# Two cross-attention and expert layers on eight cores: fused key products issued in pairs, and the last layer's self-attention steps re-ordered

## The chip, the cores and the metric

One Trainium2 chip, all 8 cores. Each core holds 4 of the 32 batches of 128 tokens, and all cores run the same program without exchanging anything. The metric is the device time of the slowest core, in microseconds (us).

## The reference, cut to what matters

Four stages follow one another, each adding to `x` (32 x 128 tokens x 128 features):

```
x = x + xattn(layernorm(x), ctx_768, L0 weights)   # 16 heads of 64, context of 77 tokens x 96
x = x + ffn0(layernorm(x))    # 16 experts of 64, groups, top 4, sigmoid router; shared 256; relu^2
x = x + xattn(layernorm(x), ctx_768, L1 weights)   # the same form, other weights
x = x + ffn1(layernorm(x))
def ffn1(x):                                       # B 4 at a time, H 128, D 512, 8 experts
    q, k, v = x @ Wq + bq, x @ Wk + bk, x @ Wv + bv
    a = softmax(q @ k.T / sqrt(128)) @ v @ Wo + bo
    x = x + a
    gates = softmax(x @ Wg + bg)
    hmid = relu(x @ W1[e] + b1[e])
    return x + sum_e gates[e] * (hmid @ W2[e] + b2[e])
```

All is float32, with outputs of full float32 quality.

## The kernel before

The program is written engine by engine: each engine has its own list of instructions in a fixed order, and semaphores tie the lists together. Nothing schedules at run time, so an engine that waits holds everything behind it in its list. The order in each list is written out by hand, and that order is what the change edits. The engines are TensorE (PE), VectorE (DVE), ScalarE (ACT), GpSimd (POOL) and the sync engine, which issues the DMAs.

**Precision.** Most products are three matmuls (`split3`, L80 to L82): a rounded high part and the remainder of each operand (hi*hi, hi*lo, lo*hi). The high part is a copy by ACT, and the remainder (`_lo`) is a subtraction by DVE or POOL. Some small products and all transposes are float32 matmuls.

**x0, x1: cross-attention of layer 0 and 1.** Queries and keys are fused per head: `f = wk_head.T @ wq_head` (96 x 128), so that `keys = f.T @ context` and the scores are `tokens @ keys`. In layer 0 `fused_pair` (L471) issues the two heads of a 128-row chunk one after the other, the even head in array rows 0 to 63 and the odd head in rows 64 to 127. In layer 1 `fused(L, q, b)` (L484) issues the products of one parity, all in the same array rows, as eight float32 matmul records a call; layer 1 has four such calls where layer 0 has two calls of sixteen. An item is half the heads of one batch, 8 items per layer. Slot k of the loop (`slot`) does, on PE: `weights_T(k-2)` (transposes of the softmax weights, L540), `scores(k)`, a fill, `attended(k-2)` (L560, values by weights), `projected(b)` (L590, the output projection of a batch whose items are done), another fill. ACT does the exponentials and copies the transposed weights and the heads' results (`attended`) out of PSUM; DVE does maxima, subtraction and sums; POOL normalises (L1921). The fills hold the work of the stage after.

**f0: the first expert stage.** The second pair of batches is normalised (`moments(1,1)`, `rstds` on POOL, `normalise(1,1)` L1455), transposed (`f0_tokens_T`), and split (`f0_tokens_lo` L1571, L1573). Then come the gate logits (L712), ten up-projections `f0_up` with `relu` and square, and on DVE the `router` (L1595 to L1646, a chain of some 30 small instructions). Between its steps DVE takes turns at remainders of layer 1's keys (`keys_lo`, L1532). When the router is done, PE transposes the gate weights (`f0_weight_T`, L729), DVE copies them (L1673), PE spreads them over rows (`f0_spread` L741), DVE multiplies (L1679), and the down-projections follow. `values(1, n)` (layer 1's value products) and `keys_ahead(p)` sit between them on PE.

**f1: the second expert stage.** Tokens are handled in two pairs of batches (0 and 1). Pair 0's self-attention is begun in the last slots of x1 (`f1_tokens_T` L868, `f1_qk`, `f1_v` L892, `f1_scores` L900, softmax on DVE, `f1_weights_T` L906, `f1_attended` L913, `f1_hidden_T` L919), finished in `f1_start`, and then `f1` runs 32 `f1_up` and 32 `f1_down` steps with pair 1's self-attention between the first of them. `keep_f1_clock` (L1004) issues matmuls whose results nobody reads.

PSUM has 8 banks. A bank is free again only when its reader is done, which is the reason for most waits.

Of the kernel before, what the change touches and what calls it, by code (L numbers as in the profile page):

```python
# [23 lines left out]
P = 128  # L24
BANK = 512
NB = 32 // CORES
PAIR = 2
# [68 lines left out]
def attended_on_act(L, j):  # L96

    return j < 2 if L == 0 else j != ITEMS - 2
# [71 lines left out]
def network(nc, a, out):  # L170
    with ExitStack() as ctx:
# [166 lines left out]

        def pair_ps(b):

            return ps[:, b * BANK:(b + 2) * BANK].rearrange("p (h c) -> p h c", h=2)[:, :, 0:KW].rearrange("p h (b k) -> p h b k", b=NB)
# [76 lines left out]
        def _(pe):  # L418
# [44 lines left out]
            def fused_pair(half, b):  # L463

                pe.wait_ge(K["wqT_sb"], half + 1)
                pe.wait_ge(K["wkT_sb"], half + 1)
# [8 lines left out]

            def fused(L, q, b):

                half, odd = q // 2, q % 2
                r = slice(DH * odd, DH * (odd + 1))
                pe.wait_ge(K["wqT_sb"], 2 * L + half + 1)  # L480
                pe.wait_ge(K["wkT_sb"], 2 * L + half + 1)
                for i in range(HALF):
                    m = HALF * half + i
                    last = T.matmul(bank(b, CD, P, i * P), wkT[r, m * CD:(m + 1) * CD], wqT[r, m * P:(m + 1) * P], start=True, stop=True)  # L484
                last.then_inc(K["f_psum"], 1)
# [78 lines left out]
            def projected(L, b, halves=(0, 1)):  # L564
# [10 lines left out]
                pe.wait_ge(S["oT_sb"], second_half(b) + 1 if 1 in halves or WO_BANK[b] == 6 else second_half(b) - 1)  # L575
# [12 lines left out]
            def projected_half(L, b, half):  # L588
                for c in range(HALF * half, HALF * (half + 1)):
                    last = T.matmul(bank(WO_BANK[b], P, P), oT[:, c, b % PAIR], wo[L][:, c * P:(c + 1) * P], start=c == 0, stop=c == NCH - 1)  # L590
                if half == 1:
                    last.then_inc(X[L]["wo_psum"], 1)

            def slot(L, k, fill):
# [7 lines left out]
                if k == ITEMS + 1:  # L602

                    projected(L, 2, (0,))
                if 2 <= k < ITEMS + 2:
                    attended(L, k - 2)
                for b in WO_SLOTS.get(k, ()):
                    projected(L, b, (1,) if b == 2 else (0, 1))
# [50 lines left out]
            def x0_fill(k, ahead):  # L659
# [30 lines left out]
                if k == 9:  # L690
                    fused(1, 0, 0)
# [95 lines left out]
            def f0():  # L787
                f0_tokens_T(0)
                fused(1, 1, 1)
                fused(1, 2, 2)  # L790
                keys_ahead(0)
                f0_tokens_T(1)
                fused(1, 3, 3)
                f0_logits()
                for i in range(CF - 1):
                    f0_up(i)
                    if i < 3:
                        keys_ahead(i + 1)
# [4 lines left out]
                pe.wait_ge(F["relu"], CF - 1)  # L803
                values(1, 2, values_bank(1, 2))
# [3 lines left out]
                f0_spread(CS + 1)  # L808
                for i in range(CS):
# [15 lines left out]
            def x1_fill(k, ahead):  # L825
# [12 lines left out]
                if ahead:  # L838
                    if k == 8:
                        f1_tokens_T(0)  # L840
# [1203 lines left out]
```

## Time and profile before

| | |
|---|---|
| time, median of 3 runs | 203.54 us (202.86, 203.54, 221.4) |
| the profiled execution, its own time | 203.95 us |
| its span, first to last instruction, slowest core (core 1) | 202.1 us (cores 200.8 to 202.1) |
| outside the span | 1.9 us |
| granted TensorE clock, core 1 | 0.997 |
| busy: PE, DVE, ACT, POOL | 95%, 76%, 65%, 37% |

All times of the trace are microseconds from the start of core 1's span. A matmul's recorded duration runs on into the next one's, so the cost of a group of matmuls is read from its start to the start of the next group. The stages lie at about 24 to 65 (x0), 65 to 97 (f0), 97 to 142 (x1, with the start of f1 in it from 132) and 144 to 200 (f1).

### The profile page before, as it was taken

The page shows a single profiled execution, that of the slowest core. Times are in us where ns is not written, and L with a number is a line of the kernel's source. Part 1 is how long each engine was busy: PE and PEld are TensorE (multiplying, and loading weights), DVE is VectorE, ACT ScalarE, POOL GpSimd, SP SyncE. Part 2 cuts the span into 40 slices and gives each one's busy share as a digit, 9 for nine tenths or more (in the row PEclk, how much of TensorE's full clock was granted, in tenths as well). Part 3 has the DMA queues.
Part 4 walks back from the last instruction along what each step waited for, and adds up shares of the span by engine and source line. Part 5 has one row for each costly group of instructions (what it writes and reads, how often), then busy time and mean ns, then how long its engine had stood idle before and what let it go on. Part 6 is the DMA issues. An engine that isn't in the chain of part 4 may idle for free.

```text
span 202.1 us, 3863 instructions; the slowest of 8 cores (200.8 to 202.1 us)
## 1 busy us (share of the span) xinstructions
PE 191.8 (95%) x1372; PEld 156.5 (77%) x1372; DVE 153.2 (76%) x325; ACT 131.7 (65%) x254; POOL 74.2 (37%) x95
## 2 busy tenths in 40 slices
PE   7798999999999998999999999999999999999994
PEld 2476867789989895665876889888898979887773
DVE  0177898687784899887788786774587888999984
ACT  2157787665570679684758886566399789966630
POOL 0010285255240103544409977585200015432220
PEclk9999999999999999999999999999999999999998
DMA  5987585000023000000033302303403008200001
GB/s 86 228 191 179 111 230 152 0 2 5 0 104 107 0 3 0 0 0 2 9 74 110 101 28 81 103 6 104 107 0 100 10 8 214 94 0 2 0 0 52
DMA packets 16565, 13.15 MB, mean 65 GB/s; under 512 B 3625, under 2 KB 14451, under 8 KB 16419
## 3 DMA queue, kind: packets, MB, share of 16 engines
q1 hardware_dynamic: 16547, 12.91, 24.5%
q8 instruction: 11, 0.18, 0.4%
q14 instruction: 7, 0.06, 0.1%
HBM read 12.63 MB, written 0.28 MB: 64 GB/s over the span
## 4 chain that ended last, share of the span: by engine, by line
PE 71%; DVE 12%; ACT 7%; DMA 3%; issue 2%; POOL 1%; SPq 1%; DVEq 0%
PE banks L80 15%; PE banks L81 12%; PE banks L82 12%; PE banks L590 7%; PE banks L560 7%; PE banks L540 6%; DMA ctx_raw<-in_ctx 3%; PE banks L484 2%; DVE kp_l L1532 1%; PE banks L651 1%; ACT x_prob L1123 1%; DVE x_prob L1482 1%; DVE f_w_l L1698 1%; DVE x_mx L1475 1%; ACT kp_h L1114 1%
## 5 line engine op out<-in xcount | busy, mean ns | idle before, releaser
L1921 POOL TENSOR_TENSOR x_prob<-x_prob,x_ri 128x308 f32<-128x308 f32 x32 | 21.7, 699 | 27.7 <-DVE x_ri L1490 27.6
L1341 ACT ACTIVATE f_h<-banks,f_cols 128x256 f32<-128x256 f32 (+1 forms) x48 | 24.5, 547 | 6.6 <-PE banks L82 5.4
L1777 DVE TENSOR_TENSOR f_hl<-f_h,f_hh 128x512 fp32r<-128x512 f32 x32 | 22.7, 721 | 2.7 <-ACT f_hh L1348 2.1
L2006 POOL TENSOR_TENSOR f_acc<-f_acc,f_part 128x256 f32<-128x256 f32 (+1 forms) x10 | 11.4, 1138 | 34.8 <-ACT f_acc L1394 19.1
L80 PE MATMUL banks<-f_hh,f_w_h 128*128 128x256 f32 (+1 forms) x58 | 20.5, 353 | 1.0 <-POOL f_hl L1953 0.4
L1129 ACT COPY x_pT<-banks 77x512 f32<-77x512 f32 x32 | 17.2, 581 | 6.6 <-PE banks L540 6.4
L80 PE MATMUL banks<-xh,f_w_h 128*128 128x256 f32 (+1 forms) x58 | 20.3, 351 | 0.6 <-ACT f_h L1207 0.4
L81 PE MATMUL banks<-xl,f_w_h 128*128 128x256 f32 (+1 forms) x58 | 19.3, 333 | 0.0
L81 PE MATMUL banks<-f_hl,f_w_h 128*128 128x256 f32 (+1 forms) x58 | 19.3, 332 | 0.0
L82 PE MATMUL banks<-f_hh,f_w_l 128*128 128x256 f32 (+1 forms) x58 | 19.2, 331 | 0.0
L82 PE MATMUL banks<-xh,f_w_l 128*128 128x256 f32 (+1 forms) x58 | 19.2, 331 | 0.0
L540 PE MATMUL banks<-ident,x_prob 128*77 128x128 f32 x128 | 18.0, 277 | 0.5 <-POOL x_prob L1921 0.5
L560 PE MATMUL banks<-x_pT,v 77*64 77x128 f32 x256 | 17.5, 279 | 0.4 <-ACT x_pT L1129 0.4
L540 PEld LDWEIGHTS banks<-ident,x_prob 128*77 128x77 f32 x128 | 14.4, 147 | 3.7 <-POOL x_prob L1921 3.4
L560 PEld LDWEIGHTS banks<-x_pT,v 77*64 77x64 f32 x256 | 13.6, 136 | 4.1 <-ACT x_pT L1129 1.9
L590 PE MATMUL banks<-wo,x_oT 128*128 128x128 f32 x128 | 16.5, 280 | 0.0
L1488 DVE TENSOR_REDUCE x_rs<-x_prob 128x8 f32<-128x616 f32 x16 | 12.6, 789 | 4.8 <-ACT x_prob L1123 4.7
L590 PEld LDWEIGHTS banks<-wo,x_oT 128*128 128x128 f32 x128 | 15.1, 192 | 1.0 <-issue 1.0
L80 PEld LDWEIGHTS banks<-f_hh,f_w_h 128*128 128x128 f32 x58 | 10.9, 188 | 6.2 <-issue 2.0
L1475 DVE TENSOR_REDUCE x_mx<-banks 128x8 f32<-128x616 f32 x16 | 12.5, 781 | 2.7 <-PE banks L82 2.7
L1123 ACT ACTIVATE x_prob<-x_prob 128x616 f32<-128x616 f32 x16 | 11.5, 719 | 4.5 <-DVE x_prob L1482 4.2
L1532 DVE TENSOR_TENSOR kp_l<-banks,kp_h 128x616 fp32r<-128x616 f32 x16 | 12.6, 789 | 2.4 <-ACT kp_h L1114 2.3
(235 smaller groups left out, 489.6 us busy)
## 6 DMA issues: line engine op xcount, KB each, us to landing
raw<-in_L_ffn_W SPq DMA_DIRECT2D x8, 512.0 KB, 4.7
wo<-in_L_xattn_Wo SPq DMA_DIRECT2D x2, 512.0 KB, 8.6
f_gb<-gates_by_expert SPq DMA_DIRECT2D x2, 512.0 KB, 5.8
f_gb<-gates_by_expert SPq DMA_DIRECT2D x1, 1024.0 KB, 8.9
raw<-in_L_xattn_Wv SPq DMA_DIRECT2D x2, 384.0 KB, 6.2
raw<-in_L_xattn_Wq SPq DMA_DIRECT2D x2, 256.0 KB, 6.4
f_h<-in_L_ffn_up_w SPq DMA_DIRECT2D x1, 512.0 KB, 10.4
f_h<-in_L_ffn_down_w SPq DMA_DIRECT2D x1, 512.0 KB, 7.5
```

The lines of the kernel that those rows point to most:

```text
L80: pe.matmul(out, a_hi, b_hi, start=first, stop=False)
L81: pe.matmul(out, a_hi, b_lo, start=False, stop=False)
L82: return pe.matmul(out, a_lo, b_hi, start=False, stop=last)
L540: last = T.transpose(bank(4 + odd, NK, P, m * P), prob[:, j % 3, HALF * odd + m], ident[:])
L560: last = T.matmul(ps[DH * odd:DH * (odd + 1), at:at + P], v[:, b, h * DH:(h + 1) * DH], pT[:, j % 2, HALF * odd + m], start=True, stop=True)
L590: last = T.matmul(bank(WO_BANK[b], P, P), oT[:, c, b % PAIR], wo[L][:, c * P:(c + 1) * P], start=c == 0, stop=c == NCH - 1)
L1129: S_.copy(pT[:, j % 2, HALF * odd:HALF * (odd + 1)].rearrange("k m t -> k (m t)"), bank(4 + odd, NK, BANK)).then_inc(X[L]["t_sb"], 1)
L1341: last = S_.activation(h1[:, s % RING1, hs], bank(s % 2, P, hs.stop - hs.start, hs.start), ACT.Relu, bias=cols[:, c:c + 1])
L1475: x_steps[L].link(V.tensor_reduce(mx[:, j % 2].rearrange("p (o m) -> p o m", o=2), sim_ps(j), AX_X, ALU.max))
L1532: V.tensor_tensor(pair_sb(kp_l, p), pair_ps(b), pair_sb(kp_h, p).bitcast(F32), ALU.subtract).then_inc(K["kp_lo"], 1)
L1777: V.tensor_tensor(hl1[:, b], h1[:, b], hh1[:, b].bitcast(F32), ALU.subtract).then_inc(M["h_lo"], 1)
L1921: G.tensor_tensor(prob[:, j % 3, hs], prob[:, j % 3, hs], ri[:, j % 2, hs].unsqueeze(2).broadcast_to([P, HALF, NK]), ALU.mult).then_inc(X[ ...
```

## The change

1. **Fused products of layer 1.** `fused(1, q, b)` on PE is removed, and `fused_pair(L, half, b)` issues even and odd heads in turn. `fused_pair(1, 0, 0)` stands at the end of slot 9 (16 records in place of 8), `fused_pair(1, 1, 2)` in f0 (16 in place of 24).
2. **f0.** On DVE `normalise(1, 1)` goes ahead of `f0_tokens_lo(0)`, and `f0_tokens_lo(1)` ahead of `fused_lo(1, 2, 2)`. ACT's `fused(1, 3, 3)` goes ahead of `f0_tokens(1)`. PE gets two unread matmuls of 512 columns (`keep_clock(2, 4)`) ahead of the logits. `keys_ahead(1..3)` and their high parts move one up-projection later, and the first `keys_lo` moves from ahead of the router into it. Gates ahead of values: `f0_weight_T`, the last `f0_up` and two spreads go ahead of `values(1, 2)`, and the copy of the transposed gates goes ahead of `low(0)` on DVE.
3. **x1, slot 6.** `projected(1, 1)` goes ahead of `attended(1, 4)` on PE. ACT does `exps(1, 6)` ahead of the copy of `attended(4)`, and copies `attended(6)` too, which was DVE's.
4. **Slots 7 and 8, f1_start.** `normalise(3, 0)` goes ahead of item 7's maxima. `f1_tokens_T(0)` goes from slot 8 to the end of slot 7, `f1_qk(0)` and `f1_scores(0)` ahead of `attended(6)`, and `f1_v(0)` behind `weights_T(7)`. Softmax of pair 0 and `f1_weights_T(0)` move forward, `f1_hidden_T(0)` goes ahead of the last half projection, and batch 3's projection uses bank 4. `w_hi(7)`, the rounding of a piece of expert weights, moves back. `keep_f1_clock(6)` becomes `keep_f1_clock(1)`.
5. **f1.** `f1_tokens_T(1)` goes behind `f1_up(2)` and `f1_qk(1)` behind `f1_down(0)`. On ACT `f1_tokens(1)` and its second copy go behind `relu(2)`. On DVE `f1_lo(0)` goes ahead of `f1_tokens_lo(1)`.

The core of the diff:

```diff
             def f0():
                 f0_tokens_T(0)
-                fused(1, 1, 1)
-                fused(1, 2, 2)
+                fused_pair(1, 1, 2)
                 keys_ahead(0)
                 f0_tokens_T(1)
-                fused(1, 3, 3)
+                pe.wait_ge(F["xT_sb"], 1)
+                keep_clock(2, 4)
                 f0_logits()
                 for i in range(CF - 1):
                     f0_up(i)
-                    if i < 3:
-                        keys_ahead(i + 1)
+                    if 0 < i < 4:
+                        keys_ahead(i)
...
-                pe.wait_ge(F["relu"], CF - 1)
-                values(1, 2, values_bank(1, 2))
                 f0_weight_T()
                 f0_up(CF - 1)
                 f0_spread(CS)
                 f0_spread(CS + 1)
+                pe.wait_ge(F["relu"], CF - 1)
+                values(1, 2, values_bank(1, 2))
...
+                if (L, k) == (1, 6):
+                    projected(1, 1)
                 if 2 <= k < ITEMS + 2:
                     attended(L, k - 2)
...
                     if k == 8:
-                        f1_tokens_T(0)
+                        f1_qk(0)
                         projected(1, 2, (0,))
+                        f1_scores(0)
...
-                if k == 8:
-                    f1_qk(0)
-                    f1_v(0)
+                if k == 7:
+                    f1_tokens_T(0)
...
             def f1_start():
 
                 weights_T(1, ITEMS - 1)
-                f1_scores(0)
-                attended(1, ITEMS - 1)
+                f1_v(0)
                 projected(1, 2, (1,))
                 f1_weights_T(0)
+                attended(1, ITEMS - 1)
+                f1_attended(0)
                 projected(1, 3, (0,))
-                f1_attended(0)
+                f1_hidden_T(0)
                 projected(1, 3, (1,))
-                f1_hidden_T(0)
-                keep_f1_clock(6)
+                keep_f1_clock(1)
...
                 f1_up(0)
                 f1_logits(0)
                 f1_up(1)
+                f1_up(2)
                 f1_tokens_T(1)
-                f1_up(2)
+                f1_down(0)
                 f1_qk(1)
-                f1_down(0)
                 f1_v(1)
...
(DVE, f0)
                 fused_lo(1, 0, 0)
+                normalise(1, 1)
                 f0_tokens_lo(0)
-                normalise(1, 1)
                 fused_lo(1, 1, 1)
+                f0_tokens_lo(1)
                 fused_lo(1, 2, 2)
-                f0_tokens_lo(1)
                 fused_lo(1, 3, 3)
...
(ACT, slots of x1, ahead of the heads' copy)
+                if k == 7:
+                    f1_tokens(0)
+                if k == 8:
+                    f1_tokens_sb(0)
+                    f1_queries(0)
+                    f1_exps(0)
...
(ACT, f1)
                 f1_relu(0)
-                f1_tokens(1)
                 f1_hi(0)
                 f1_relu(1)
-                f1_tokens_sb(1)
                 f1_gate_exps(0)
                 f1_relu(2)
+                f1_tokens(1)
+                f1_tokens_sb(1)
```

## Rows read from the trace of the kernel before

**Rows 1.** The page: granted TensorE clock in 40 slices, 9 is full

```profile
PEclk9999999999999999999999999999999999999998
```

**Rows 2.** Windows: stretch, length, busy by engine with counts, clock, DMA

```profile
76.00:84.00 8.00, 7.44 (x32) 4.79 (x31) 6.71 (x26) 7.51 (x14) 3.32 (x4) 1.00 0.00 0
...
131.00:144.00 13.00, 12.64 (x111) 10.96 (x112) 7.92 (x22) 7.70 (x17) 7.99 (x10) 1.00 0.30 75
...
165.00:195.00 30.00, 29.90 (x163) 25.21 (x163) 28.71 (x42) 23.59 (x41) 11.38 (x10) 1.00 0.19 53
```

**Rows 3.** Timeline of PE: start, duration; fused products and what follows

```profile
9.45 1.12 PE L471 MATMUL banks<-x_wqT,x_wkT 64*96 64x128 f32 x16
10.50 1.25 PE L425 MATMUL banks<-xT 128*128 128x512 bf16 x5
...
64.81 1.11 PE L484 MATMUL banks<-x_wqT,x_wkT 64*96 64x128 f32 x8
65.85 0.44 PE L706 MATMUL banks<-ident,xn 128*128 128x128 f32 x2
66.22 1.63 PE L484 MATMUL banks<-x_wqT,x_wkT 64*96 64x128 f32 x16
67.78 0.41 PE L80 MATMUL banks<-cT_h,fused_h 96*128 96x308 f32 x1
```

**Rows 4.** Timeline of DVE, opening of f0, up to the router's first instruction

```profile
70.81 0.69 DVE L1528 TENSOR_TENSOR fused_l<-banks,fused_h 96x512 fp32r<-96x512 f32 x1 [0.49 <-ACT fused_h L1110]
...
71.42 0.79 DVE L1532 TENSOR_TENSOR kp_l<-banks,kp_h 128x616 fp32r<-128x616 f32 x1
...
72.12 0.18 DVE L1595 TENSOR_SCALAR f_ex<-f_ex 128x64 f32<-128x64 f32 x1
```

**Rows 5.** Timeline of PE, DVE and POOL between the router's end and the weighting

```profile
81.89 0.23 DVE L1646 TENSOR_TENSOR x_oT<-f_cw,x_oT 128x64 fp32r<-128x64 f32 x1
...
82.63 1.14 DVE L1667 TENSOR_TENSOR f_hl<-f_h,f_hh 128x512 fp32r<-128x512 f32 x1 [0.52 <-ACT f_hh L1215]
...
83.19 1.49 POOL L1959 TENSOR_TENSOR x_oT<-x_oT 128x512 f32<-128x512 f32 x1
83.38 0.60 PE L729 MATMUL banks<-ident,x_oT 128*80 128x128 f32 x4
...
84.02 0.69 DVE L1673 CAST f_cwT<-banks 80x512 fp32r<-80x512 f32 x1 [0.24 <-PE banks L729]
...
84.63 0.68 DVE L1667 TENSOR_TENSOR f_hl<-f_h,f_hh 128x512 fp32r<-128x512 f32 x1
...
85.30 1.28 DVE L1679 TENSOR_TENSOR f_h<-f_h,banks 128x512 f32<-128x512 f32 x2
```

**Rows 6.** Timeline of x1's slots 6 to 8, all engines

```profile
125.95 2.05 PE L590 MATMUL banks<-wo,x_oT 128*128 128x128 f32 x16
...
129.66 1.09 PE L560 MATMUL banks<-x_pT,v 77*64 77x128 f32 x16
...
131.57 0.72 ACT L1123 ACTIVATE x_prob<-x_prob 128x616 f32<-128x616 f32 x1 [0.19 <-DVE x_prob L1482]
...
134.39 0.39 PE L80 MATMUL banks<-xh,f_qk_h 128*128 128x256 f32 x1
...
136.53 0.61 PE L900 MATMUL banks<-f_kT,f_qT 128*128 128x128 f32 x4
```

**Rows 7.** Timeline, the end of x1 and the opening of f1

```profile
142.32 1.62 PE L1004 MATMUL banks<-f_w_h 128*128 128x512 f32 x6
142.39 0.29 DVE L1500 TENSOR_TENSOR x<-x,banks 128x128 f32<-128x128 f32 x1 [0.47 <-PE banks L590]
...
143.89 0.36 PE L80 MATMUL banks<-xh,f_w_h 128*128 128x256 f32 x1
...
147.19 0.36 PE L80 MATMUL banks<-xh,f_qk_h 128*128 128x256 f32 x1 [0.25 <-issue]
...
149.91 0.61 PE L900 MATMUL banks<-f_kT,f_qT 128*128 128x128 f32 x4
```

More of the change, by code:

```diff
@@ L96, in attended_on_act @@
 def attended_on_act(L, j):
-    return j < 2 if L == 0 else j != ITEMS - 2
+    return L == 1 or j < 2
 def second_half(b):
@@ L337, in network, with wo_ps @@
         WO_SLOTS = {5: (0,), 6: (1,), 9: (2, 3)}
+        def wo_ps(L, b):
+            return bank(4, P, P) if (L, b) == (1, 3) else bank(WO_BANK[b], P, P)
         def pair_ps(b):
@@ L474, in fused_pair @@
                             last.then_inc(K["f_psum"], 1)
[L476 to L485, printed above, removed]
             def keys(L, p, b):
@@ L588, in projected_half, with projected_part @@
             def projected_half(L, b, half):
-                for c in range(HALF * half, HALF * (half + 1)):
-                    last = T.matmul(bank(WO_BANK[b], P, P), oT[:, c, b % PAIR], wo[L][:, c * P:(c + 1) * P], start=c == 0, stop=c == NCH - 1)
-                if half == 1:
+                projected_part(L, b, HALF * half, HALF * (half + 1))
+            def projected_part(L, b, c0, c1):
+                for c in range(c0, c1):
+                    last = T.matmul(wo_ps(L, b), oT[:, c, b % PAIR], wo[L][:, c * P:(c + 1) * P], start=c == 0, stop=c == NCH - 1)
+                if c1 == NCH:
                     last.then_inc(X[L]["wo_psum"], 1)
@@ L690, in x0_fill @@
                 if k == 9:
-                    fused(1, 0, 0)
+                    fused_pair(1, 0, 0)
                 if k == 8:
@@ L1143, in slot @@
                     weights_T(1, 0, (0,))
+                if (L, k) == (1, 6):
+                    exps(L, k)
                 if 2 <= k < ITEMS + 2 and attended_on_act(L, k - 2):
@@ L1147, in slot @@
                     values(0, VALUES[0][2, False], 7)
-                if k < ITEMS:
+                if k < ITEMS and (L, k) != (1, 6):
                     exps(L, k)
@@ L1223, in f0 @@
                 fused(1, 2, 2)
+                fused(1, 3, 3)
                 f0_tokens(1)
                 keys_ahead(0)
-                fused(1, 3, 3)
                 f0_sigmoids()
@@ L1229, in f0 @@
                     f0_relu(i)
-                    if i < 3:
-                        keys_ahead(i + 1)
+                    if 0 < i < 4:
+                        keys_ahead(i)
                     if i not in SQ_ON_POOL:
@@ L1509, in slot @@
                     keys_lo(1, 7, KEYS1_BANK[7])
+                if (L, k) == (1, 7):
+                    normalise(3, 0)
                 if k < ITEMS:
@@ L1783, in x1_fill @@
                     if k == 7:
-                        normalise(3, 0)
+                        f1_tokens_lo(0)
                     if k == 8:
-                        f1_tokens_lo(0)
+                        f1_keys()
+                        f1_maxima(0)
                     return
```

44 lines of the change are left out of this document (19 added, 25 removed).

## The prediction

> **What bounds the kernel now.** I read the page first: PE is busy for 95% of the span (the table above) at a full granted clock [rows 1]. That is not the end of it, since recorded matmuls overlap one another, so I cut the span into stages. In f1 PE is saturated, 29.90 us of 30 in the stretch 165 to 195 [rows 2]: there only matmul work counts, and whatever starts that stream earlier is won, if the stream doesn't then wait inside. In f0 it is not so. Between 76 and 84 ACT is busy 7.51 of 8 us and DVE 6.71 [rows 2], and the next stage waits for a chain on DVE: normalise, split, router, gate copy, weighting. So I asked of every edit which engine's list is the last to arrive at two points: the first weighting in f0 (DVE, 85.30 [rows 5]) and the first up-projection of f1 (PE, 143.89 [rows 7]), and then whether f1's opening keeps what it is given.
>
> **The change part by part.**
>
> *Fused products.* Sixteen records issued in alternating rows take 10.50 - 9.45 = 1.05 us. In the layer-1 form eight take 65.85 - 64.81 = 1.04, sixteen (two calls) 67.78 - 66.22 = 1.56, and the fourth call is like the first [rows 3]. So 3.64 us of PE become two times 1.05 = 2.10, 1.54 less. In slot 9 sixteen take the time of eight, so nothing downstream moves there. The whole 1.54 falls in f0's opening: 0.5 ahead of `keys_ahead(0)`, 1.04 ahead of the logits. The two new unread matmuls take back about 2 x 0.26 (six such span 143.89 - 142.32 = 1.57 [rows 7]), leaving 1.0 us. PE is not what the router waits for, though.
>
> *f0, DVE.* DVE's list has one hole before the router, 0.49 us of waiting for ACT's last fused copy [rows 4]. With the products ready a microsecond sooner this hole closes. The moves of `normalise` and `f0_tokens_lo(1)` change the order, not the sum. The first `keys_lo` took 72.12 - 71.42 = 0.70 ahead of the router; now it runs inside it, where there is room for it in DVE's list but not in time. So the router starts 0.49 + 0.70 earlier and takes 0.70 longer: it ends **0.49 earlier**. What is late next: PE's `keys_ahead(2)` needs the bank that the first `keys_lo` frees. That remainder now comes after the router's first eight or so steps, so I reckon with a PE wait near 0.9 us there and a similar hole in ACT's list behind it. ACT is the busiest engine of that stretch [rows 2]; the up-projections then end only 0.3 to 0.5 earlier in place of 1.0. I take 0.4 off for f0 up to the router's end. Bounds: 1.0 off (the PE figure, if ACT has no hole) and 0.3 on (if the hole costs more than PE's head start).
>
> *f0, gates ahead of values.* Before, the router ends at 82.12 (81.89 + 0.23), and DVE then waits 0.52, does `low(0)` (1.14), waits 0.24, copies the gates (0.69), does `low(1)` (0.68), and weights at 85.30: 3.18 us in all [rows 5]. PE's transposes stood behind three value matmuls and began at 83.38, 1.26 after the router's end. Now they begin at once; from their start to the copy's start are 84.02 - 83.38 = 0.64, plus about 0.15 for the semaphore. So DVE waits 0.8, copies 0.69, and does two remainders of 0.68, or one of 0.68 and one of 1.14. Sum 2.85 to 3.31 against 3.18: **0.3 off to 0.1 on**, I take 0. The gate copy is some 1 us earlier, but the weighting sits behind the same two remainders; the move helps PE (spreads) and not DVE. The displaced value matmuls (0.7 us) go beside them, where PE has room.
>
> The long `low(0)`, 1.14 us, ran while POOL had squares, one of them of 1.49 us from 83.19 to 84.68; the same form took 0.68 from 84.63 on, behind it [rows 5]. The Trainium skill, page "SBUF — State Buffer", says that VectorE with two SBUF inputs and GpSimd share one port pair as an exclusive lock held for a whole instruction, which speaks against this move: the delayed `low(0)` now falls on the second, longest square. By that rule the sum would be 3.31, by an undisturbed `low(0)` 2.85.
>
> *Slots 6 to 8.* In slot 6 PE's list merely swaps; the projection took 125.95 to about 127.9 [rows 6] and now starts ahead of item 4's heads' product, which takes 1.05 between starts, so at 124.9; batch 1's update, statistics and normalisation come 1.05 earlier. The heads' product of item 4 follows and slot 7 starts as before. So `f1_tokens_T(0)` can go behind `attended(5)`, at 129.66 + 1.09 = 130.75 [rows 6], and, a copy by ACT and a subtraction by DVE later, `f1_qk(0)` at about 132.25, against 134.39 [rows 6]. But ACT now does pair 0's tokens and the heads' copy ahead of `exps(7)`: that moves from 131.57 to about 132.3 [rows 6]. Behind it are queued the two copies for `weights_T(6)`, the second token copy and the queries, four instructions of 0.4 to 0.5 us; they end near 134.9, and `f1_scores(0)` goes at 134.95 against 136.53 [rows 6]. PE, with nothing it may do in between, idles about 0.9 us there and holds `attended(6)`, from about 133.4 to 135.4. The rest of PE's list up to `f1_up(0)` is the list of before, shuffled. From 131.0 to 144.0 it was busy 12.64 us [rows 2]. Without five of the six unread matmuls (5 x 0.26 = 1.3), without the token transposes that now precede it (0.3) and without the 0.1 of `f1_up(0)` that lies in the window, 10.9 are left; overlapping records overstate that by some 0.3, so 10.6. `weights_T(6)` starts at 131.05, and the waits are 0.3 ahead of `f1_qk(0)`, 0.9 ahead of the scores and 0.3 ahead of `attended(7)`, whose weights ACT copies behind `w_hi(7)`: 131.05 + 10.6 + 1.5 = **143.15 for the first up-projection, 0.74 earlier**. The five unread matmuls are 1.3 of that, so the re-ordering by itself costs 0.6. DVE's token remainder, whose transposes went out a microsecond earlier, is just in time. Bounds: 1.3 earlier if ACT's copies catch up, 0 if not.
>
> *f1's opening.* Pair 1 gets no such gift. Its last projection half now stands behind `f1_hidden_T(0)`: x is updated at 143.1 in place of 142.39 [rows 7], 0.7 later, and its normalisation with it (145.9). Its tokens on ACT stand behind `relu(2)`, which ends near 147.1; DVE's remainder follows, and `f1_qk(1)` goes at 148.0 against 147.19 [rows 7]. PE has `f1_down(0)` at 146.6 (its remainder waits behind the normalisation on DVE) and idles about 0.5 ahead of it and 0.7 behind it. The values and `f1_up(3)` follow, and `f1_scores(1)` stands at 149.95 against 149.91 [rows 7]. By that point both kernels have done the same matmuls, so **the 0.74 is spent**. I put f1 at 0.1 later, for the semaphores, with bounds of 0.7 earlier (nothing spent) and 0.7 later (ACT's order costs twice what I count).
>
> *Sum.* f0 -0.4 and 0, f1 +0.1: -0.3 us. Against the profiled execution's own 203.95 (span 202.1 and 1.9 around it), which lies 0.4 above the median, that is 203.65; on the median of 203.54 it is **203.2**. Everything else, slots 0 to 5 and f1 behind the scores, is unchanged work.
>
> **The rivals.**
>
> - *PE's head start is kept.* ACT shows no hole in f0 and the pair-1 chain has slack: f0 -1.0 (as the products and fillers give), f1 -0.7. Sum -1.7: 201.8. For it: PE's share of 95%, and the small wait before `f1_qk(1)` of only 0.25 [rows 7]. Against it: DVE's list is the later one in f0. Chance 0.22.
> - *The port takes f0's gain.* `low(0)` and `low(1)` both run beside POOL squares, 1.14 each: the stretch is 0.8 + 0.69 + 2.28 = 3.77, 0.6 more than 3.18. Sum -0.4 + 0.6 + 0.1 = +0.3: 203.8. For it: the two long rows [rows 5]; against it: `low(1)` at 84.63 was not stretched. It is the lock of the Trainium skill's "SBUF — State Buffer" at its fullest. Chance 0.12.
> - *Slower: the tokens of pair 1 on ACT.* If `relu(2)` ends later than 147.9 (its up-projection waits for `relu(0)`'s bank, and `relu(0)` for the hidden-state copies ahead of it), `f1_qk(1)`, values, scores and softmax of pair 1 all slide, and `f1_down` behind them. Each 0.1 beyond is 0.1 on the end; at 0.9 with f0 at 0 the time is 204.4. It decides from `f1_qk(1)` later than about 148.3. For it: ACT's list in x1's end is already behind by 0.7 by my count. Chance 0.13.
> - *The clock.* Five unread matmuls are gone, and PE gets waits of 0.5 to 0.9 us near 134, 146 and 147. All of [rows 1] is at the 2.4 GHz level, with waits of that size in it. If the grant fell to 1.2 GHz for three microseconds of work, those take three more: 206.2. Chance 0.03.
>
> **How the numbers follow.** The forecast, a gain between 0 and 0.9, has 0.5. The range reaches from the first rival (201.8, less a little for scatter of the median) to beyond the third: 201.6 to 204.7. Two per cent of this time is 4.1 us, about what a measurement of this kernel can tell from no change; only the clock, or a deadlock-like wait that I don't see, reaches that, so within 2% has 0.95.
>
> **What would show it.** Right: fused products in two groups of 1.05 us; router's first instruction near 71.0 and its last near 81.6; the gate copy about a microsecond earlier but the first weighting only 0.2 to 0.6 earlier; PE idle ahead of `f1_scores(0)`; first up-projection of f1 near 0.7 earlier than f0's gain alone gives; `f1_scores(1)` not. Wrong: a first weighting over 0.8 earlier, no PE wait at `keys_ahead(2)`, `f1_qk(1)` that follows `f1_down(0)` without a wait, or a slice of the clock row below 9 in the middle.

## The result, and the profile after

Against the kernel before, the changed one takes **0.9956 of its time (95% interval 0.9939 to 0.9972)**: medians 202.66 and 203.51 us, so 0.9 us faster (0.6 to 1.2 by the interval). The forecast was 203.2. The profiled execution took 202.45 us, its span 200.6 on the slowest core, with a full granted clock on all eight. A few executions of several of these kernels come out near 220 us, with the cores of one die at a lower granted clock; no ratio here counts them.

Two spans can't be laid side by side to a tenth: layer 1's first fused product starts anywhere from 62.7 to 64.8 us in these two traces, depending on core and run. The spread arises as the first loads land: layer 0's first fused product already lies 55.3 to 55.4 us ahead of it on all sixteen cores. Counted from layer 1's first fused product the steps of a kernel agree on all cores to 0.1 us or little more, except where the text names cores that differ. The table holds the start of a step (of its only or last instruction where the step says "last", and for pair 1's steps; otherwise of its first), read on each core and counted from there, as a median of the eight.

| step | before | after | f0 alone | x1, f1 alone | fillers out | fillers back |
|---|---|---|---|---|---|---|
| router, first instruction | 7.31 | 6.28 | 6.28 | 7.31 | 7.31 | 6.28 |
| router, last | 17.07 | 16.75 | 16.75 | 17.08 | 17.08 | 16.75 |
| gate copy | 19.21 | 18.03 | 18.04 | 19.20 | 19.20 | 18.03 |
| first weighting | 20.49 | 19.84 | 19.85 | 20.48 | 20.48 | 19.84 |
| f0, first update of x | 32.35 | 31.86 | 31.85 | 32.33 | 32.32 | 31.84 |
| pair 0's scores | 71.70 | 68.99 | 71.21 | 69.47 | 71.68 | 68.99 |
| last update of x in x1 | 77.56 | 77.02 | 77.07 | 77.50 | 77.54 | 77.02 |
| first relu of f1 | 80.05 | 78.04 | 79.56 | 78.54 | 80.02 | 79.14 |
| pair 1's scores | 85.41 | 84.25 | 84.93 | 84.74 | 85.38 | 85.34 |
| pair 1's hidden transposes | 91.02 | 89.86 | 90.53 | 90.36 | 90.99 | 90.96 |
| pair 1's gate transposes | 97.48 | 96.32 | 97.00 | 97.17 | 97.45 | 97.41 |
| last update of x | 134.66 | 133.51 | 134.16 | 134.33 | 134.60 | 134.59 |

At the end the steps give 1.15 us, inside the interval of the measured time. Of these 0.49 us come from f0 and another 0.66 from x1 and f1. All of it is in place by pair 1's scores (1.16), and f1's saturated stretch hands it on. As before [rows 1, 2], the clock row is full there, and PE is busy for 29.87 of 30 us in that stretch (windows: start and end, length, then busy time and count of PE, weight loads, DVE, ACT, POOL, and the clock; the last two numbers are of the DMA):

```profile
PEclk9999999999999999999999999999999999999999
```

```profile
165.00:195.00 30.00, 29.87 (x157) 24.65 (x156) 28.76 (x42) 22.05 (x38) 11.01 (x10) 1.00 0.18 53
```

The timeline of the changed kernel's slowest core in f0 (start, duration, engine, line; in brackets the idle time before and who ended it), PE first:

```profile
64.44 1.12 PE L475 MATMUL banks<-x_wqT,x_wkT 64*96 64x128 f32 x16
65.49 0.44 PE L705 MATMUL banks<-ident,xn 128*128 128x128 f32 x2
...
65.86 1.12 PE L475 MATMUL banks<-x_wqT,x_wkT 64*96 64x128 f32 x16
...
67.10 0.38 PE L80 MATMUL banks<-cT_h,fused_h 96*128 96x308 f32 x1
...
73.28 0.41 PE L80 MATMUL banks<-cT_h,fused_h 96*128 96x308 f32 x1 [0.30 <-DVE kp_l L1537]
```

Sixteen alternating records take 65.49 - 64.44 = 1.05 us, as those of layer 0 did [rows 3]. The second key product waits 0.30 us for the key remainder (0.29 to 0.31 on the eight cores), where 0.9 was reckoned. Then DVE and POOL at the router's end:

```profile
81.18 0.23 DVE L1651 TENSOR_TENSOR x_oT<-f_cw,x_oT 128x64 fp32r<-128x64 f32 x1
...
81.49 1.04 POOL L1961 TENSOR_TENSOR x_prob<-x_prob 128x512 f32<-128x512 f32 x1 [4.25 <-DVE x_oT L1651]
...
82.46 0.69 DVE L1676 CAST f_cwT<-banks 80x512 fp32r<-80x512 f32 x1 [1.05 <-PE banks L728]
82.48 3.76 POOL L1961 TENSOR_TENSOR x_oT<-x_oT 128x512 f32<-128x512 f32 x2
...
83.07 1.28 DVE L1672 TENSOR_TENSOR f_hl<-f_h,f_hh 128x512 fp32r<-128x512 f32 x2
...
84.27 1.27 DVE L1683 TENSOR_TENSOR f_h<-f_h,banks 128x512 f32<-128x512 f32 x2
...
85.64 1.16 DVE L1672 TENSOR_TENSOR f_hl<-f_h,f_hh 128x512 fp32r<-128x512 f32 x1
```

From 81.41 to 84.27 are 2.86 us, against 3.18 [rows 5]. Both remainders ran undisturbed (1.28 for two). POOL's two squares took 3.76: the first of them 2.77, as it ends 0.90 us behind the second remainder, and the other 1.03. That other one in turn holds DVE's third remainder (1.16 at 85.64, where 0.69 is usual), so not all of the gain at the weighting reaches the update of x.

In the kernel before, the long first remainder of [rows 5] (82.63 to 83.77) belongs to a POOL square that [rows 5] doesn't show, and not to the one from 83.19 on:

```profile
82.19 1.04 POOL L1959 TENSOR_TENSOR x_prob<-x_prob 128x512 f32<-128x512 f32 x1 [3.45 <-DVE x_oT L1646]
83.19 1.49 POOL L1959 TENSOR_TENSOR x_oT<-x_oT 128x512 f32<-128x512 f32 x1
```

The square began first, at 82.19, and ends at 83.23; the remainder ends 0.55 us behind it. The next square, from 83.19, meets the remainder that already runs and ends 0.90 behind that one. So 1.49 is a square that waited, not a long one.

Beside [rows 6, 7] stand the slots and the opening of f1:

```profile
131.07 0.72 ACT L1123 ACTIVATE x_prob<-x_prob 128x616 f32<-128x616 f32 x1
131.47 0.36 PE L80 MATMUL banks<-xh,f_qk_h 128*128 128x256 f32 x1 [0.41 <-issue]
...
131.69 1.05 ACT L1129 COPY x_pT<-banks 77x512 f32<-77x512 f32 x2
...
132.64 0.38 ACT L1300 COPY xT<-banks 128x256 f32<-128x256 f32 x1
...
132.90 0.48 ACT L1306 ACTIVATE f_qT<-banks,f_cols 128x256 f32<-128x256 f32 x1
...
133.44 0.71 PE L900 MATMUL banks<-f_kT,f_qT 128*128 128x128 f32 x4
...
141.19 0.48 PE L1004 MATMUL banks<-f_w_h 128*128 128x512 f32 x1
...
141.47 0.29 DVE L1503 TENSOR_TENSOR x<-x,banks 128x128 f32<-128x128 f32 x1
141.50 0.36 PE L80 MATMUL banks<-xh,f_w_h 128*128 128x256 f32 x1
...
144.71 0.84 ACT L1344 ACTIVATE f_h<-banks,f_cols 128x256 f32<-128x256 f32 x2
...
145.43 0.39 ACT L1295 CAST xh<-banks 128x256 fp32r<-128x256 f32 x1
...
146.37 0.36 PE L80 MATMUL banks<-xh,f_qk_h 128*128 128x256 f32 x1 [0.49 <-issue]
...
148.33 0.65 PE L900 MATMUL banks<-f_kT,f_qT 128*128 128x128 f32 x4
```

ACT's second token copy (132.64) is recorded with 0.38 us, but the queries follow it after 0.26. The first up-projection starts at 141.50. Pair 1's tokens (145.43) stand behind the relu at 144.71, and PE idles 0.49 us in front of `f1_qk(1)` at 146.37.

### The profile page after: what moved, and what is told of

Same layout as the page of the kernel before. It is cut to its first block, busy times and chain, and to the rows that moved or that the text cites. A ratio compares the mean times of both kernels' runs of the same rounds, so it can differ in the third digit from the quotient of the medians.

```text
span 200.6 us, 3856 instructions; the slowest of 8 cores (198.9 to 200.6 us)
## 1 busy us (share of the span) xinstructions
PE 190.1 (95%) x1369; PEld 154.2 (77%) x1369; DVE 153.0 (76%) x324; ACT 132.0 (66%) x255; POOL 75.3 (38%) x95
## 4 chain that ended last, share of the span: by engine, by line
PE 68%; DVE 14%; ACT 9%; DMA 3%; issue 3%; POOL 1%; SPq 1%; ACTq 0%; DVEq 0%
PE banks L80 14%; PE banks L81 11%; PE banks L82 11%; PE banks L553 8%; PE banks L586 7%; PE banks L533 6%; DMA ctx_raw<-in_ctx 3%; DVE kp_l L1537 2%; PE banks L475 2%; ACT x_pT L1129 2%; PE banks L650 1%; ACT kp_h L1114 1%; ACT x_prob L1123 1%; DVE x_prob L1485 1%; DVE f_w_l L1702 1%
## 5 line engine op out<-in xcount | busy, mean ns | idle before, releaser
L1114 ACT CAST kp_h<-banks 128x616 fp32r<-128x616 f32 x16 | 10.8, 675 | 5.6 <-PE banks L82 5.5
```

The lines of the kernel that those rows point to most:

```text
L1114: S_.copy(pair_sb(kp_h, p), pair_ps(b)).then_inc(K["kp_hi"], 1)
```

## The experiments

All times below are counted as in the table, and "end" is the last update of x.

**The two halves.** `f0_alone` is the kernel before with items 1 and 2 of the change, `x1_alone` the kernel before with items 3 to 5.

> The kernel before with only the edits up to the end of f0 (pairs, the order on DVE and ACT, two unread matmuls, gates ahead of values). The forecast: 0.4 us faster than before, all of it there by the first weighting. As the changed kernel's trace stands against before (core medians, counted from layer 1's first fused product, first weighting 0.60 earlier, f0's first update of x 0.50 earlier): 0.5 us faster, ratio 0.9975, and the gain of 0.5 kept to the end. Rival, that what comes early in x1 and f1 waits for something fixed in time (expert weights arriving): first update of x 0.5 earlier but the end less than 0.2 earlier.

> The kernel before with only the edits in slots 6 to 8, f1_start and f1's opening. The forecast said 0.1 us slower (first relu of f1 0.74 earlier, pair 1's scores not earlier). If the two halves of the change simply add, as the changed kernel's trace suggests: first relu of f1 1.0 to 1.1 earlier than before, pair 1's scores 0.15 earlier... counted from f0's first update of x the changed kernel has -1.35 for the first relu, -0.5 for pair 1's scores and -0.5 at the end, so 0.4 to 0.5 us faster, ratio 0.9978. Rival, that the re-ordering only pays because f0 ended sooner: at the end within 0.1 of before.

Measured, as for every kernel below, as the ratio to the kernel before with its 95% interval, and steps as in the table. `f0_alone`: 0.9988 (0.9958 to 1.0017); first weighting 0.64, update of x 0.50 and end 0.50 earlier. `x1_alone`: 0.9946 (0.9923 to 0.9969); pair 1's scores 0.67 earlier, end 0.33. The halves add: 0.48 + 0.67 = 1.15 at the scores, against 1.16. So f0's gain isn't eaten later, and the forecast of nothing for x1 and f1 was the miss. The ratios alone wouldn't say so: they are of the slowest core, whose start varies, and `x1_alone` seems as fast as the whole change. The mean span of all cores over the executions that the ratios count is 200.99 us before, 200.70 for `f0_alone` and 200.54 for `x1_alone`, 0.29 and 0.45 less, which stands nearer to the steps.

Core 7 of `f0_alone` is an exception, and it matters further down: its weighting comes 1.16 us later than on its neighbours, with the same instructions up to there.

```profile
81.43 0.69 DVE L1660 CAST f_cwT<-banks 80x512 fp32r<-80x512 f32 x1 [1.07 <-PE banks L718]
82.03 2.43 DVE L1656 TENSOR_TENSOR f_hl<-f_h,f_hh 128x512 fp32r<-128x512 f32 x2
...
81.43 1.04 POOL L1947 TENSOR_TENSOR x_oT<-x_oT 128x512 f32<-128x512 f32 x1
```

Between pair 1's hidden and gate transposes `x1_alone` gives 0.35 back, and DVE there has a gap that no recorded event ends:

```profile
158.25 0.17 DVE L1770 TENSOR_TENSOR f_gates<-f_gates,f_gmax 128x16 f32<-128x16 f32 x1
158.70 0.43 DVE L1791 CAST f_hh<-f_h 128x512 fp32r<-128x512 f32 x1 [0.27 <-issue]
```

In the changed kernel the same cast follows without it:

```profile
158.28 0.17 DVE L1758 TENSOR_TENSOR f_gates<-f_gates,f_gmax 128x16 f32<-128x16 f32 x1
158.38 0.42 DVE L1779 CAST f_hh<-f_h 128x512 fp32r<-128x512 f32 x1
```

**The unread matmuls at f1's start.** `fillers_out` is the kernel before with one of the six, `fillers_back` the changed kernel with six.

```diff
# fillers_out                 # fillers_back
-    keep_f1_clock(6)         -    keep_f1_clock(1)
+    keep_f1_clock(1)         +    keep_f1_clock(6)
```

> The kernel before with one unread matmul in place of six at the start of f1, nothing else. Theory A, the re-ordering makes the gain: here the first up-projection already waits for the remainder of pair 0's hidden state, which ends with the last unread matmul, so first relu at most 0.1 earlier and the time unchanged (ratio 1.000 within 0.001). Theory B, the unread matmuls held PE and removing five is the gain: 0.5 us faster or more. Theory C, the clock: a slice of granted clock below full near 143 us, and 0.5 us or more slower.

> The changed kernel with six unread matmuls in place of one. In it the remainder of pair 0's hidden state is ready as the single one ends, so five more push the first up-projection 1.2 us back. Theory A (pair 0's head start counts for the end): 0.4 us or more slower than the changed kernel, ratio to before 0.998 or above. Theory B (pair 1's chain of update, normalisation, tokens, products is what sets the opening, and it is fixed by the last update of x): pair 1's scores and the end move by less than 0.2 us, ratio to before 0.9956 as for the changed kernel.

Measured: `fillers_out` 0.9993 (0.9968 to 1.0018), end 0.06 earlier; `fillers_back` 0.9992 (0.9967 to 1.0017), first relu 1.10 and end 1.08 later than in the changed kernel. In the old order the fillers lay in a wait that is there anyhow; in the new order they are on the path, though they buy nothing there. With six of them the new order stands at -0.07 at pair 1's scores, f0's 0.48 in it: by itself it loses about 0.4. Only the two together win, and neither half would have been taken for a gain alone.

**Gates ahead of values.** In `values_first` the third value product goes back ahead of the transposes, and DVE's `low(0)` ahead of the gate copy.

```diff
+                pe.wait_ge(F["relu"], CF - 1)
+                values(1, 2, values_bank(1, 2))
                 f0_weight_T()
...
                 router(next_keys)
+                low(0)
                 dve.wait_ge(F["cwT_psum"], 1)
                 V.tensor_copy(cwT[:], bank(7, LOW + NE, TOK)).then_inc(F["cwT_sb"], 1)
-                low(0)
                 low(1)
```

> The changed kernel with the third value product ahead of the gate transposes again, and the first remainder ahead of the gate copy on DVE, as before. The forecast's sum for this edit was 0 (DVE's list is the later one): then the first weighting, counted from layer 1's first fused product, stays at 19.9 us and the end where it is. Rival, read from the two traces (router's last instruction to first weighting 3.4 us before and 3.1 after): 0.3 us later at the weighting and at the end, and a third, the port: the first remainder is stretched to 1.14 us again, as it was in the kernel before beside a POOL square.

Measured: 0.9953 (0.9926 to 0.998). Gate copy 0.69 later (18.72), first weighting 0.17 later, update of x 0.01 earlier, end 0.04 later. This item is worth next to nothing, since the weighting stands behind the same two remainders either way. They are stretched here, as the port rival of this run has it, to 1.31 and 0.76 us (0.68 each in the changed kernel). The first stretch is hidden, since DVE waits for PE's transposes behind it; the second is 0.08 of the 0.17 at the weighting, which are made up again by the update of x.

**Pairs against single products.** `single_fused` issues layer 1's four groups of eight in the same array rows again, at the changed kernel's places.

```diff
-                    fused_pair(1, 0, 0)
+                    fused_single(1, 0, 0)
...
-                fused_pair(1, 1, 2)
+                for q in (1, 2, 3):
+                    fused_single(1, q, q)
```

> The changed kernel with the layer-1 fused products in calls of one parity again (one in slot 9, three where the pair stood), all else kept. PE then has 1.5 us more ahead of the transposes of the second pair of batches. Theory A (the forecast: DVE is the later list and the pairs only close its 0.49 us hole): router's first instruction up to 1.0 us later, its last about 0.5 later, end 0.5 later. Theory B (PE's head start is what counts): all of the 1.5 us at the first weighting and at the end. Theory C (ACT's relus have caught up by the router's end anyway): less than 0.2 at the first weighting.

Measured: 1.0000 (0.9973 to 1.0026). Router 0.86 later, first weighting 0.86, update of x 0.85, end 0.89, alike on all eight cores. (The profiled execution took 206.26 us, because two of its cores start layer 1 only at 65.9 and 67.3; counted from there they agree with the rest.) The pairs are more than all of f0's 0.49: without them f0's update of x stands 0.36 behind the kernel before. So the rest of item 2 costs that much where PE has no room for it: its two unread matmuls, the key products' move, or the last group of eight, which stood behind the first key product before and stands ahead of it here. Which of them isn't shown.

**Keys one up-projection earlier.** `keys_old` takes back that move alone.

```diff
-                    if 0 < i < 4:
-                        keys_ahead(i)
+                    if i < 3:
+                        keys_ahead(i + 1)
...
+                next_keys()
                 router(next_keys)
```

> The changed kernel with layer 1's key products in f0 where they were (one up-projection sooner on PE and ACT, the first key remainder ahead of the router on DVE), pairs and all else kept. The forecast: moving the remainder into the router ends the router no sooner, so the router's first instruction comes 0.7 us later and its last at the same time; PE's wait ahead of the second key product, 0.3 to 0.5 us, goes away. The pairs alone were worth 0.8 us and f0 as a whole 0.5, so something in f0 costs 0.3. Theory A: it is this move (PE's wait and the hole in ACT's list behind it): first weighting and end 0.2 to 0.4 us earlier than the changed kernel. Theory B: it is not; end within 0.1.

Measured in a single execution: 202.82 beside 203.34 for the kernel before. Router's first 0.70 later and its last where it was, as the forecast had it, and the gate copy 0.06 later. But the first weighting is **1.17 later**, the update of x 0.58 and the end 0.94, alike on all eight cores, which neither theory has. DVE and POOL at the router's end:

```profile
80.98 1.04 POOL L1962 TENSOR_TENSOR x_prob<-x_prob 128x512 f32<-128x512 f32 x1 [3.55 <-DVE x_oT L1651]
81.98 1.04 POOL L1962 TENSOR_TENSOR x_oT<-x_oT 128x512 f32<-128x512 f32 x1
82.01 0.69 DVE L1677 CAST f_cwT<-banks 80x512 fp32r<-80x512 f32 x1 [1.11 <-PE banks L728]
82.62 2.40 DVE L1672 TENSOR_TENSOR f_hl<-f_h,f_hh 128x512 fp32r<-128x512 f32 x2
...
83.39 1.08 POOL L1962 TENSOR_TENSOR x_oT<-x_oT 128x512 f32<-128x512 f32 x1 [0.36 <-ACT x_oT L1209]
84.94 1.27 DVE L1684 TENSOR_TENSOR f_h<-f_h,banks 128x512 f32<-128x512 f32 x2
```

DVE's two remainders take 2.40 us here and 1.28 in the changed kernel; POOL's squares take 1.04 to 1.08 each here, and 2.77 and 1.03 there. Of the 1.17 at the weighting 1.12 are these remainders, so it isn't the order of the keys that costs, but who runs first of two instructions that meet in both kernels. Two things can be read from the rows. One of the two keeps its own time, and the other ends 0.55 us (a remainder) or 0.90 us (a square) after it, in every such meeting from the router's end to the last weightings, on every core of these traces. And in `keys_old` and in the kernel before it is the one that began first that keeps its time. That agrees with the exclusive port lock of the Trainium skill, page "SBUF — State Buffer", section "SBUF: two separate sides", by which the one that starts first has the shared ports for its whole instruction. The changed kernel doesn't fit at first sight: its square begins at 82.48, 0.6 us ahead of the remainders, and waits for both. But it begins 0.02 behind the gate copy.

The race is close. On 66 traced cores with the changed kernel's order POOL's square starts 0.01 to 0.05 us behind the gate copy, and the square then waits for both remainders. On all eight cores of `keys_old` it starts 0.02 to 0.05 ahead of the copy, and on core 7 of `f0_alone` together with it, to within 0.01, and there the remainders lose. So the copy seems to settle who goes first; it takes 0.69 us in every case, and no run here shows how it does that. So the port rival of the prediction is a real one, worth 1.1 us at the weighting and 0.6 at the update of x, and the changed kernel escapes it by a few hundredths of a microsecond on nearly every core. My theory that the keys' move costs the router 0.2 to 0.4 is not borne out: the gate copy gains 0.06 by it.

**Waits at f1's opening.** `opening_old` gives f1's opening its old order.

```diff
                 f1_up(1)
-                f1_up(2)
                 f1_tokens_T(1)
-                f1_down(0)
+                f1_up(2)
                 f1_qk(1)
+                f1_down(0)
...
                 f1_relu(0)
+                f1_tokens(1)
                 f1_hi(0)
                 f1_relu(1)
+                f1_tokens_sb(1)
                 f1_gate_exps(0)
                 f1_relu(2)
-                f1_tokens(1)
-                f1_tokens_sb(1)
                 f1_queries(1)
...
-                f1_lo(0)
                 f1_tokens_lo(1)
+                f1_lo(0)
```

> The changed kernel with f1's opening in the order of before on PE, ACT and DVE (pair 1's tokens ahead of the third up-projection and of its relu). The forecast took ACT's order there for the loser (tokens behind relu(2) costs the whole of pair 0's head start): then pair 1's scores come up to 0.7 us earlier than in the changed kernel. Rival: pair 1's normalisation comes too late for the old order, since it is tied to the last update of x which moved little, so PE and ACT stand still in front of it and pair 1's scores and the end come 0.3 to 0.8 us later than in the changed kernel.

Measured: 0.9965 (0.9929 to 1.0001), pair 1's scores 0.08 and end 0.06 later. PE only has its wait elsewhere, 0.69 ahead of the token transposes and not 0.49 ahead of `f1_qk(1)`:

```profile
144.72 0.44 PE L867 MATMUL banks<-ident,xn 128*128 128x128 f32 x2 [0.69 <-DVE xn L1458]
...
146.13 0.36 PE L80 MATMUL banks<-xh,f_qk_h 128*128 128x256 f32 x1 [0.26 <-issue]
```

`tokens_sooner` keeps the new order but for ACT's token copy; `tokens_queries` also moves pair 0's token copy and the weights' rounding behind work that PE wants first.

```diff
# tokens_sooner
                 f1_gate_exps(0)
-                f1_relu(2)
                 f1_tokens(1)
+                f1_relu(2)
                 f1_tokens_sb(1)
# tokens_queries: that, and
                 if k == 8:
-                    f1_tokens_sb(0)
                     f1_queries(0)
...
             def f1_start():
-                w_hi(7)
+                f1_tokens_sb(0)
                 weights_T(1, ITEMS - 1)
+                w_hi(7)
```

> The changed kernel with three moves on ACT: pair 1's tokens ahead of relu(2), pair 0's queries and exponentials ahead of its second token copy, and that copy and the weights' copies ahead of the rounding of the seventh weight piece. If PE's waits of 0.2 us at pair 0's scores and of 0.5 us at pair 1's products are real bounds: pair 0's scores 0.25 earlier, first relu of f1 0.2 earlier, pair 1's scores and the end 0.3 to 0.6 us earlier than the changed kernel. Rival: relu(2) later by the same amount holds f1_up(4) and PE loses there what it won, end within 0.1.

> The changed kernel with only one of the three ACT moves of the last experiment: pair 1's tokens ahead of relu(2). With all three, pair 0's scores came 0.3 sooner, first relu of f1 0.1 later, and pair 1's values, scores and the end 0.6 sooner. Theory A (pair 1's tokens are the bound): all of the 0.6 us at pair 1's scores and at the end, pair 0's scores unchanged. Theory B: the queries' move counts as well, and this one alone gives 0.3 or less.

Measured: `tokens_queries` 0.9928 (0.9891 to 0.9965), pair 0's scores 0.24 earlier but first relu 0.15 later, pair 1's scores 0.52 and end 0.54 earlier than the changed kernel. `tokens_sooner`, a single execution: 201.29 beside 203.34; pair 0's scores and first relu within 0.01, pair 1's scores 0.67 and end **0.66 earlier**, alike on all eight cores. In its timeline the copy comes ahead of the relu, and PE has no wait ahead of `f1_qk(1)` (145.19):

```profile
143.79 0.44 PE L867 MATMUL banks<-ident,xn 128*128 128x128 f32 x2
144.26 0.37 ACT L1295 CAST xh<-banks 128x256 fp32r<-128x256 f32 x1
144.53 0.84 ACT L1344 ACTIVATE f_h<-banks,f_cols 128x256 f32<-128x256 f32 x2
...
145.19 0.36 PE L80 MATMUL banks<-xh,f_qk_h 128*128 128x256 f32 x1
...
147.15 0.65 PE L900 MATMUL banks<-f_kT,f_qT 128*128 128x128 f32 x4
```

So the tokens behind `relu(2)` did cost the changed kernel, by the mechanism of the third rival; and the extra moves of `tokens_queries` cost 0.12 to 0.15.

**The unread matmuls of f0.** `no_f0_clock` is the changed kernel without its two; `sooner_bare` is `tokens_sooner` without those and without f1's last one.

```diff
# no_f0_clock                 # sooner_bare: that, and
-    keep_clock(2, 4)         -    keep_f1_clock(1)
```

> The changed kernel without the two unread matmuls ahead of the gate logits in f0. The logits wait for the second token copy on ACT, and in the changed kernel that copy is done 0.05 us before the unread matmuls are. Theory A: they are hidden, everything within 0.1 us. Theory B: PE's logits come up to 0.2 sooner but DVE's list decides, so router's first instruction is unchanged. Theory C, the clock: without them the granted clock drops in a slice near 70 us and f0's end is later.

> The changed kernel with pair 1's tokens ahead of relu(2) on ACT and with none of the unread matmuls in the opening of f0 (two) and of f1 (one). Theory A: the tokens' move is worth 0.7 us at the end, the two unread matmuls nothing, the last one at most 0.1, and no grant is lost: 0.7 to 0.8 us faster than the changed kernel, so 1.6 to 1.8 faster than before, ratio to before 0.991 to 0.993. Theory B, the clock: without any unread matmul the grant falls near the opening of f0 or f1, first relu of f1 or pair 1's scores come later than in the run with the tokens' move alone, and the gain over the changed kernel is under 0.4 us.

Measured: `no_f0_clock`, a single execution, 202.88. On five cores every step is within 0.1 of the changed kernel's. On cores 0, 2 and 3 the first weighting, the update of x and the end are each 1.0 to 1.1 later. The clock row of core 0, then the windows of core 0 and of core 4:

```profile
PEclk9999999999999979999999999999999999999999
```

```profile
70.00:80.00 10.00, 9.68 (x40) 7.43 (x39) 8.59 (x37) 8.19 (x15) 2.08 (x2) 0.84 0.01 2
```

```profile
70.00:80.00 10.00, 9.39 (x44) 6.73 (x43) 9.25 (x38) 9.12 (x17) 2.08 (x2) 1.00 0.01 2
```

PE on core 0 after its wait for the transposed tokens, and on core 1 after the same wait:

```profile
68.32 1.04 PE L711 MATMUL banks<-f_gate,xT 128*128 128x16 f32 x8 [0.55 <-ACT xT L1198]
...
70.20 0.63 PE L80 MATMUL banks<-xh,f_w_h 128*128 128x512 f32 x1
70.62 0.63 PE L81 MATMUL banks<-xl,f_w_h 128*128 128x512 f32 x1
```

```profile
69.13 1.04 PE L711 MATMUL banks<-f_gate,xT 128*128 128x16 f32 x8 [0.55 <-ACT xT L1198]
...
70.79 0.40 PE L80 MATMUL banks<-xh,f_w_h 128*128 128x512 f32 x1
71.03 0.39 PE L81 MATMUL banks<-xl,f_w_h 128*128 128x512 f32 x1
```

The matmuls start 0.42 us apart on core 0 and 0.24 on core 1: the granted clock is at its 1.2 GHz level on the one and at 2.4 on the other. `sooner_bare`: 0.9942 (0.9911 to 0.9973). Its profile shows the same on cores 0 and 3 (weighting 20.88 for 19.84, end 133.9 for 132.8). In 8 of its 12 runs the slowest core is one with a mean clock of 0.988 to 0.992, and 16 of 96 core records lie there; of the changed kernel's 160 one does. Removing the two saves nothing at any step and costs 1.0 to 1.1 us wherever the grant falls, and the time is that of the slowest core. f1's last one isn't missed.

**Best version.** By the steps it is `tokens_sooner`: 0.7 us under the changed kernel and 1.8 under the kernel before. Its time of 201.29 is a single one; `tokens_queries`, 0.1 behind it by the steps, has a ratio of 0.9928 over ten executions.

## Why the prediction was off where it was

The time (202.66 for 203.2) lies inside the stated range, but near the forecast mainly because the whole change is small beside 200 us. The gain does not fit: -0.3 us was the sum, the measured interval is -0.6 to -1.2, and the steps give -1.15 at the end. Of the 0.85 us between, 0.76 are in x1 and f1.

*Fused products.* Right: 1.05 us a group; and `single_fused` prices the pairs at 0.85 where they reach PE's list whole.

*f0, DVE.* Right in size, -0.4 against -0.49 at the update of x, partly by cancelling. The router starts 1.03 earlier and not 1.19, and ends 0.32 earlier and not 0.49. PE's wait at the second key product is 0.30 and not 0.9, with ACT's hole of 0.83 behind it. The stretch from the router's end to the weighting is 0.3 shorter where I took 0, at the lower bound of my 2.85 to 3.31.

*f0, gates ahead of values.* Right for the time: `values_first` moves the end by 0.04. Of the 0.33 at the weighting 0.17 are this move. The other half stands already at the gate copy, which starts 1.97 us behind the router's last step in `values_first` and 2.14 in the kernel before; why isn't shown. The prediction read the port wrongly, though. It took the long `low(0)` to be stretched by the square from 83.19 to 84.68 and that one to be the longest; it was stretched by the square before, and 1.49 is the time of a square that waited. So the square that `low(0)` now meets isn't a long one by itself. Where the remainders do lose, in `keys_old`, the stretch is 4.0 us, beyond the 3.31 of that sum and the 3.77 of the rival. That it is 2.86 here is partly luck: a few hundredths of a microsecond decide it.

**The step that failed is the size of *Slots 6 to 8*, and with it *f1's opening*.** It said that the first up-projection comes 0.74 earlier and that "the 0.74 is spent" by `f1_scores(1)`. The first relu is 2.01 earlier, less f0's 0.49: **1.52**, outside my bound of 1.3. Of it 0.85 are spent by pair 1's scores, and 0.67 stay. So the sum's f1 term was -0.66, where I had +0.1 with a bound of just 0.7. My own first rival named -0.7 for f1, but with f0 at -1.0, which didn't come.

Where the size went wrong shows when both traces are laid together at slot 6's scores (changed kernel's times + 0.87). The transposes of pair 0's tokens start at 130.62 (forecast 130.75). From them to `exps(7)` I had 1.55 us on ACT's list and the trace has 1.32, so it starts at 131.94 and not at 132.3. From `exps(7)` to `f1_scores(0)` I had 2.65 and the trace has 2.37, so the scores go at 134.31 and not at 134.95. I had summed that list from recorded durations (0.38 to 0.48 each for a copy), but starts lie 0.26 apart behind the token copy. On PE's side `f1_qk(0)` came as forecast, at 132.34 (132.25), behind a wait of 0.41; of the 0.9 us that I put ahead of the scores at most 0.2 is there, and nothing of the 0.3 at `attended(7)`. `f1_up(0)` comes at 142.37 for 143.15, 0.78 sooner, and 0.64 of that stand already at `f1_scores(0)`. From there on my offsets held: the last update of x at 142.34 for 143.1, `f1_qk(1)` 147.24 for 148.0, `f1_scores(1)` 149.20 for 149.95, each with the same 0.75 of the head start in it.

*The rivals.* PE's head start was kept in f1 and not in f0. The port didn't take f0's gain here, though in `keys_old`, and on one core of `f0_alone`, it does. The tokens of pair 1 cost 0.7, but less than what the slots gained, so the time didn't go to the other side. The clock stayed full in the changed kernel, with waits of 0.3 to 0.5 us in it.

**Open:** why `x1_alone` and `keys_old` lose 0.35 between pair 1's hidden and gate transposes (DVE's gap of 0.26 to 0.28 is on all eight cores of both, and no event in the trace ends it); which part of item 2 costs the 0.36 in `single_fused`; and what the gate copy has to do with the race at the port.

## What to carry to other kernels

Cost the list of an in-order engine by the distance between starts in the trace, never by recorded durations, and add a wait only where such a list really arrives late: a tenth too much for each of a few copies made half a microsecond, and that half was taken for a wait of PE. Test unread matmuls one place at a time, with the order they will live in: here six were free in the old order, cost 1.1 in the new one, and two others save 1.0 us on the cores where the clock would fall. Where VectorE and GpSimd meet, ask which of the two starts first and by how much, and look at every core: a harmless move can turn the order round and cost more than it was meant to win. After a re-ordering of an in-order engine look at the first copy behind the new neighbour: one line moved ahead of one relu was worth as much as the whole rest of the change's second half.

## What the hardware showed beyond that

- The granted clock falls on some cores and not on others, in one run of one program, after the same wait of 0.55 us and the same instructions: 3 of 8 cores in `no_f0_clock`, 2 in `sooner_bare`. It costs 1.0 to 1.1 us each time, in ten microseconds at a mean clock of 0.84. Two unread 512-column matmuls ahead of the logits prevent it nearly always (1 of 160 core records).
- VectorE's remainders (two SBUF inputs, 0.68 us alone) and GpSimd's squares (1.04 alone) don't share the loss when they meet. One keeps its time, and the other ends 0.55 us (remainder) or 0.90 us (square) after it: two remainders take 2.40 us and the squares 1.04 to 1.08 each, or 1.28 and 3.76 for two. Which of the two it is hangs here on 0.05 us or less between the start of a square and that of a VectorE copy ahead of the remainders.
- Cores of one run start layer 1 up to 2 us apart (63.4 to 65.6 in `values_first`) and still agree on every later step to 0.1 us or little more, where neither of these two effects hits one of them.
